# Attention's prologue moved into the last iterations of the embedding's block

### What does this kernel compute?

```python
h = tok(x)                                   # 8 x 1024 tokens, width 512
h = h + attn(layernorm(h))
h = h + ffn(layernorm(h))

def tok(ids):                                # table rows: 64 freq, 64 phase, 64 amp, 512 bias
    theta = 2 * pi * freq[ids] * t + phase[ids]
    wave = concatenate([amp[ids] * sin(theta), amp[ids] * cos(theta)])
    return wave @ W_proj.T + b_proj + token_bias[ids]

def attn(x):                                 # 16 heads of 32
    Q, K, V = (x @ w.T + b for w, b in ((q_w, q_b), (k_w, k_b), (v_w, v_b)))
    S = K @ Q.T * 32 ** -0.5                 # per head; rows i, columns j
    S = where(j > i, -inf, S) - (i - j)      # causal, linear decay
    return softmax(S) @ V @ o_w.T + o_b

def ffn(x):                                  # mixture of experts
    ...                                      # 32 experts, top 6, capacity 192, and a shared expert
```

### Which lines change?

The work of the prologue is done by the embedding's block. TensorE's projections ("leads" 0 to 11) start in iteration 7 and run between the transpositions of iteration 8; row scores start when the last hidden row is out. They use banks of the embedding (a projection bank `ps_wave[0]`, one set of four banks for row scores), where the prologue took row banks from a ring of six. The normalised rows of batch 0 are loaded earlier, and the tiles that both blocks need lie in memory that they share. The attention's block starts with step 0. Not shown: the views into the shared tiles, the semaphores and the renaming of tiles.

```diff
+LEAD_AT = {(7, 1): ((0, 0, 4),), (7, 3): ((1, 0, 4),), (7, 7): ((2, 0, 4),), (8, 0): ((3, 0, 4),), (8, 1): ((4, 0, 2),),
+           (8, 2): ((4, 2, 4),), (8, 3): ((5, 0, 2),), (8, 4): ((5, 2, 4),), (8, 5): ((6, 0, 2),), (8, 6): ((6, 2, 4),)}
+LEAD_TAKEN_AT = {(7, 5): (0, 2), (8, 0): (2, 3), (8, 1): (3, 4), (8, 3): (4, 5), (8, 5): (5, 6), (8, 7): (6, 7)}
+LEAD_TAKEN_LATE = 7
+MAXIMA_TURNED_BEFORE = 9
...
+        rows = [common.early_rows(), sb("rows1", [P, NT, NROW]), common.embed_rows()]
+        hidden = [sb(f"hidden{k}", [P, NT, D])[:] for k in range(2)] + [common.embed_hidden()]
...
+        row_banks = [*ps_hid, ps_wave[1]]
...
+        def lead_bank(n):
+            return ps_wave[n % 2 if n < 2 else 0]
...
+                if b == NB - 3:
+                    sp.wait_ge(hidden_done, NT * (NB - 2))
+                    sp.wait_ge(normed_out[0], 16)
+                    sp.dma_start(first[:, :, 0:HALF], dram["normed_t"][0, :, :, 0:HALF]).then_inc(common.normed_half_in, 16)
+                    sp.dma_start(first[:, :, HALF:T], dram["normed_t"][0, :, :, HALF:T]).then_inc(common.normed_in, 16)
+                    sp.dma_start(decay, io["c_decay"]).then_inc(decay_in, 16)
...
-                    sp.wait_ge(hidden_done, NT * (NB - 2))
-                    sp.wait_ge(normed_out[0], 16)
-                    first = common.normed_t()
-                    sp.dma_start(first[:, :, 0:HALF], dram["normed_t"][0, :, :, 0:HALF]).then_inc(common.normed_half_in, 16)
-                    sp.dma_start(first[:, :, HALF:T], dram["normed_t"][0, :, :, HALF:T]).then_inc(common.normed_in, 16)
+                    sp.wait_ge(hidden_done, NT * (NB - 1))
+                    for dst, name in ((before_f, "c_before"), (key_shift_f, "c_key_shift"), (max_cols_f, "c_max_cols")):
+                        sp.dma_start(dst, io[name]).then_inc(masks_in, 16)
...
+            def make_masks():
+                dve.wait_ge(masks_in, 16 * 3)
+                nc.vector.tensor_copy(ident_b, ident[:])
+                nc.vector.tensor_copy(before_b, before_f)
+                nc.vector.tensor_scalar(mask_b, before_f, NEG, None, ALU.mult)
+                nc.vector.tensor_copy(common.key_shift(), key_shift_f)
+                nc.vector.tensor_copy(max_cols, max_cols_f).then_inc(masks_made, 1)
+
+            def row_maxima(k):
+                if k == 0:
+                    dve.wait_ge(decay_in, 16)
+                    dve.wait_ge(row_max_reset, 1)
+                i, c, j0, width = row_shape(k)
+                at = T - P - i * P + j0
+                for h in range(HG):
+                    if h == N_UNUSED:
+                        dve.wait_ge(row_done, HG * k + 1)
+                    wait_apart(dve, row_full, HG * k + h + 1, passed)
+                    nc.vector.tensor_tensor_reduce(unused[:, (HG * k + h) % N_UNUSED, 0:width], row_banks[h][:, 0:width],
+                                                   decay[:, at:at + width], 1.0, NEG, ALU.add, ALU.max,
+                                                   row_max[:, i, h, c:c + 1]).then_inc(row_done, 1)
+
+            def maxima_of_half():
+
+                dve.wait_ge(masks_made, 1)
+                dve.wait_ge(row_done, HG * HALF_GROUPS)
+                tiles = slice(0, NT // 2)
+                cols = max_cols[:, tiles, :].rearrange("p i (h d) -> p i h d", d=HD)[:, :, :, 0]
+                nc.vector.tensor_tensor(cols, row_max[:, tiles, :, 0], row_max[:, tiles, :, 1], ALU.max).then_inc(max_done, 1)
...
+            for k in range(N_GROUPS):
+                if k == HALF_GROUPS:
+                    make_masks()
+                row_maxima(k)
+                if k == HALF_GROUPS:
+                    maxima_of_half()
...
+            def take_lead(n):
+
+                kind, half = PROJECTIONS[n % N_PROJ]
+                g, cols = n // N_PROJ, slice(half * HALF, (half + 1) * HALF)
+                act.wait_ge(lead_full, n + 1)
+                if kind == "v":
+                    act.wait_ge(hidden_done, NT * (NB - 1))
+                    if g == 1:
+                        act.wait_ge(masks_made, 1)
+                    nc.scalar.activation(values[g][:, half * NT // 2:(half + 1) * NT // 2, :],
+                                         lead_bank(n)[:].rearrange("p (t m) -> p t m", m=P),
+                                         ACT.Identity).then_inc(lead_free, 1)
+                else:
+                    if n == 0:
+                        act.wait_ge(hidden_out[2], 16 * 2)
+                    of_key, bias, scale = (0, common.q_b, SCALE) if kind == "q" else (1, common.k_b, 1.0)
+                    nc.scalar.activation(queries_keys[g][of_key][:, cols], lead_bank(n)[:], ACT.Identity,
+                                         bias=bias[:, g:g + 1], scale=scale).then_inc(lead_free, 1)
+
+            def take_row_shift():
+                act.wait_ge(maxima_full, 1)
+                nc.scalar.activation(row_shift[:, 0:HALF], ps_tr[0][:], ACT.Identity)
...
+                    for n in range(*LEAD_TAKEN_AT.get((b, t), (0, 0))):
+                        take_lead(n)
...
+            for n in range(LEAD_TAKEN_LATE, 2 * N_PROJ):
+                if n == MAXIMA_TURNED_BEFORE:
+                    take_row_shift()
+                take_lead(n)
...
+            def lead(n, c0, c1):
+
+                kind, half = PROJECTIONS[n % N_PROJ]
+                g, cols, bank = n // N_PROJ, slice(half * HALF, (half + 1) * HALF), lead_bank(n)
+                w = common.projections["qkv".index(kind)]
+                if c0 == 0:
+                    if n == 0:
+                        pe.wait_ge(common.normed_half_in, 16)
+                        for arrived in common.weights_in:
+                            pe.wait_ge(arrived, 16)
+                        pe.wait_ge(waves_t_done, 2 * NB)
+                    if n == 2:
+                        pe.wait_ge(common.normed_in, 16)
+                    wait_from_1(pe, lead_free, n if n > 2 else n - 1)
+                if kind == "v":
+                    for t in range(c0, c1):
+                        at = half * HALF + t * P
+                        for c in range(DC):
+                            mm = nc.tensor.matmul(bank[:, t * P:(t + 1) * P], first[:, c, at:at + P],
+                                                  w[:, c, g * P:(g + 1) * P], start=(c == 0), stop=(c == DC - 1))
+                else:
+                    for c in range(c0, c1):
+                        mm = nc.tensor.matmul(bank[:], w[:, c, g * P:(g + 1) * P], first[:, c, cols],
+                                              start=(c == 0), stop=(c == DC - 1))
+                if c1 == DC:
+                    mm.then_inc(lead_full, 1)
+
+            def row_scores(k):
+
+                i, c, j0, width = row_shape(k)
+                queries, keys = queries_keys[0]
+                if k == 0:
+                    pe.wait_ge(hidden_done, NT * NB)
+                    pe.wait_ge(lead_free, 2)
+                if k == 4:
+                    pe.wait_ge(lead_free, 4)
+                wait_from_1(pe, row_done, HG * k)
+                for h in range(HG):
+                    dims = slice(h * HD, (h + 1) * HD)
+                    nc.tensor.matmul(row_banks[h][:, 0:width], keys[dims, i * P:(i + 1) * P],
+                                     queries[dims, j0:j0 + width], start=True, stop=True).then_inc(row_full, 1)
+
+            def turn_maxima():
+                pe.wait_ge(max_done, 1)
+                pe.wait_ge(normed_t_done, NT * NB)
+                for i in range(NT // 2):
+                    mm = nc.tensor.matmul(ps_tr[0][:, i * P:(i + 1) * P], max_cols[:, i, :], ident_b, start=True, stop=True)
+                mm.then_inc(maxima_full, 1)
...
+                    if b == NB and t > 0:
+                        row_scores(t - 1)
+                    for n, c0, c1 in LEAD_AT.get((b, t), ()):
+                        lead(n, c0, c1)
                 if b > 0:
                     turn(b - 1, NT - 1)
+            for k in range(NT - 1, N_GROUPS):
+                if k == MAXIMA_TURNED_BEFORE:
+                    turn_maxima()
+                row_scores(k)
+                lead(k, 0, DC)
...
-            for dst, name in consts:
-                sp.dma_start(dst[:], io[name]).then_inc(consts_in, 16)
-            sp.dma_start(before_f, io["c_before"]).then_inc(consts_in, 16)
-            sp.dma_start(key_shift_f, io["c_key_shift"]).then_inc(consts_in, 16)
-            sp.dma_start(max_cols_f, io["c_max_cols"]).then_inc(consts_in, 16)
...
-            sp.wait_ge(dense_full, N_PROLOGUE)
...
-            for n, (kind, half) in enumerate(PROJECTIONS * 2):
-                if kind == "v":
-                    take_values(n // N_PROJ, half, dense(n))
-                else:
-                    take_projection(n // N_PROJ, kind, half, dense(n))
-            take_maxima(0, 0, dense(N_PROLOGUE - 1))
...
-            dve.wait_ge(consts_in, 16 * N_CONSTS)
```

(152 more changed lines are left out.)

### Where does the old version spend its time?

The page is one execution under the profiler, slowest core; times in us unless marked ns, Lnnn a source line. Parts: engine busy times, 40 slices in busy tenths (PEclk is TensorE's granted clock), DMA queues, the critical chain, the costliest instruction groups (busy, mean ns, idle before and its releaser), DMA issues. The chain is left out here.

```text
span 3573.7 us, 61644 instructions
## 1 busy us (share of the span) xinstructions
PE 3211.0 (90%) x20366; PEld 1661.6 (46%) x20366; DVE 2111.2 (59%) x5862; ACT 1218.6 (34%) x2823; POOL 1669.2 (47%) x924
## 2 busy tenths in 40 slices
PE   4567999999999999999999999999999998787997
PEld 2333434444444444444444444444444444355775
DVE  6853344466646664666466646664666467655655
ACT  3661333333333332333233323333333233311111
POOL 5740345355435553555355535553555356543332
PEclk8878999999999999999999999999999998878999
DMA  5872300112121101010101010101010100206996
GB/s 178 307 267 63 108 31 1 45 48 79 52 75 34 37 14 57 16 37 13 55 19 37 13 55 19 37 13 55 19 37 13 54 19 13 77 1 184 258 256 146
DMA packets 123825, 253.64 MB, mean 71 GB/s; under 512 B 38844, under 2 KB 41532, under 8 KB 121072
## 3 DMA queue, kind: packets, MB, share of 16 engines
q1 hardware_dynamic: 79168, 200.36, 16.8%
q0 software_dynamic: 44048, 49.26, 5.4%
q10 hardware_dynamic: 288, 0.00, 0.0%
HBM read 144.61 MB, written 202.16 MB: 97 GB/s over the span
## 5 line engine op out<-in xcount | busy, mean ns | idle before, releaser
L979 POOL TENSOR_TENSOR a_first_probs<-a_first_probs,a_probs 128x2048 f32<-128x2048 f32 (+2 forms) x256 | 950.3, 3712 | 936.8 <-ACT a_probs L1064 845.1
L1234 DVE CUSTOM_DVE_ANT_0 a_unused<-a_ps_ring,a_work 128x512 bf16<-128x512 f32 (+3 forms) x1536 | 779.1, 555 | 818.1 <-PE a_ps_ring L1574 814.0
L1064 ACT ACTIVATE a_probs<-a_ps_ring 128x512 f32<-128x512 f32 (+3 forms) x1280 | 508.4, 473 | 373.5 <-PE a_ps_ring L1608 266.8
L1598 PE MATMUL a_ps_ring<-a_k_t,a_q_t 32*128 32x512 f32 (+3 forms) x3072 | 434.1, 535 | 87.3 <-DVE a_row_max L1234 64.3
L1574 PE MATMUL a_ps_ring<-a_q_t,a_k_t 32*128 32x512 f32 (+3 forms) x3072 | 389.1, 545 | 14.5 <-DVE a_row_max L1234 12.5
L990 POOL DMA_INDIRECT d_slots<-a_rows,a_place_i x349 | 347.1, 994 | 78.8 <-issue 70.7
L986 POOL TENSOR_TENSOR a_attn_t<-a_attn_t,a_sum_inv 128x512 f32<-128x512 f32 x64 | 81.9, 1280 | 483.6 <-DVE a_sum_inv L1249 483.5
L1598 PEld LDWEIGHTS a_ps_ring<-a_k_t,a_q_t 32*128 32x128 f32 x3072 | 153.8, 184 | 288.2 <-issue 128.3
L1574 PEld LDWEIGHTS a_ps_ring<-a_q_t,a_k_t 32*128 32x128 f32 x3072 | 144.0, 188 | 281.8 <-issue 255.4
L1621 PE MATMUL a_ps_heads<-a_probs,a_values 128*32 128x512 f32 (+3 forms) x2560 | 265.6, 488 | 0.0
L1562 PE MATMUL a_ps_dense<-a_work,a_q_w 128*128 128x512 f32 x512 | 242.0, 616 | 16.4 <-PEq L142 7.5
(11 more groups left out here) (284 smaller groups left out, 4364.4 us busy)
## 6 DMA issues: line engine op xcount, KB each, us to landing
d_hidden<-e_hidden SPq DMA_DIRECT2D x7, 2048.0 KB, 8.2
d_normed_t<-e_normed_t SPq DMA_DIRECT2D x7, 2048.0 KB, 12.2
a_work<-d_normed_t SPq DMA_DIRECT2D x7, 2048.0 KB
a_hidden<-d_hidden SPq DMA_DIRECT2D x56, 256.0 KB, 2.8
out<-a_hidden SPq DMA_DIRECT2D x56, 256.0 KB
d_slots<-a_rows SPq DMA_DIRECT2D x32, 408.8 KB, 5.9
x_rows<-d_slots SPq DMA_DIRECT2D x32, 408.8 KB
x_w_gate<-w_gate SPq DMA_DIRECT2D x16, 512.0 KB
```

Of the source, the lines that this page charges most:

```text
L979: nc.gpsimd.tensor_tensor(total_of, total_of, probs_of(m)[:, :, 0:width], ALU.add).then_inc(added, 1)
L1064: nc.scalar.activation(probs_of(m)[:, h, 0:width], score_bank(m, h)[:, 0:width], ACT.Exp).then_inc(exp_done, 1)
L1234: nc.vector.tensor_tensor_reduce(unused[:, (HG * k + h) % N_UNUSED, 0:width], row_bank(k, h)[:, 0:width], decay[:, at:at + width], 1.0, NE ...
L1598: nc.tensor.matmul(score_bank(m, h)[:, 0:width], q_t[st.g][dims, j * P:(j + 1) * P], k_t[st.g][dims, i0:i0 + width], start=True, stop=False)
```

### What were the times without the change?

| | |
|---|---|
| median of 3 runs | 3523.21 us (3518.63 to 3529.84) |
| span of the profiled execution | 3573.7 us |
| TensorE busy | 3211.0 us (90%) |
| VectorE busy | 2111.2 us (59%) |
| ScalarE busy | 1218.6 us (34%) |
| GpSimd busy | 1669.2 us (47%) |

### Did it help?

The kernel now needs 1.2% less time.

The kernel took 3479.3 us after the change (median of 4 runs, 3476.11 to 3491.25) against 3523.57 us before (3518.63 to 3529.84). The ratio is 0.9878, with a 95% interval of 0.9862 to 0.9894: faster by 1.2%, or by 37 to 49 us.

What follows compares the result with a forecast made beforehand. It took TensorE as the prologue's longest engine, not full; leads to 248 us, tiles 274, five more rounds 298, slower clock 302, block change about 5 put first scores near 306 instead of 342, hence 3487 us, range 3473 to 3504.

Steps and rivals of the forecast that it cites:

- a gain of 36 us: Start of the first scores in attention's first step: near 306 us instead of 342.
- TensorE has room in the embedding's last iterations: Embedding's last two iterations: TensorE busy 9.5 of 20 us around the block change, at half the clock, so prologue work fits.
- waits of 2.2 us for the maxima: Old prologue: row scores wait 2.22 us for VectorE to free banks, as four 0.69 us maxima stand between two rounds.
- iteration 7 is not free: Embedding's iteration before the last: TensorE already 13.8 us of 20 busy, so projections 0 and 1 lengthen it about 6.5 us.
- The sum: Moved prologue: two leads end at 248, seven tiles with masks at 274, five more rounds at 298, slower clock at 302.
- the 4 us: Moved prologue: 4 us allowed for lower clock stretches, taking its end from 298 to 302 us.
- the block change takes about 5 us: Between embedding and attention: transfers long done by then, so the change should take about 5 us.
- the 306 forecast: Attention's first step: first scores start near 306 us, after the prologue's end at 302 and a block change of about 5.
- The clock: TensorE in the prologue: projections take 3.7 us at full clock, 4.66 where it dropped; 4 us allowed for lower clock stretches.
- the loop over batches is unchanged: Loop over batches after the prologue: claimed unchanged, no size given.
- The strongest way to end slower: Embedding's end: projections stall every tile, row scores run in series with maxima, low clock holds; about 3535 us, slower 0.03.

### Why was the prediction right, and where its account was not?

The forecast was a gain of 36 us, to 3487 us, with a range of 3473 to 3504; the kernel took 3479.3 us, a ratio of 0.9878 (0.9862 to 0.9894). What moved is the start of the first scores. Counted from the start of the embedding's iteration 7 it came 37.4 us earlier. Another 3.0 us lie behind it, where the stretch up to the load of batch 1's rows took 131.86 us in place of 134.85. The rest of the 44 us between the medians lies within the interval, 37 to 49 us.

**The main cause is that TensorE waits much less in this stretch, 12.3 us in place of 37.7, and the reordering of row scores and projections gives more of that than the overlap with the embedding.** Counted from the start of iteration 7 to the first scores:

| kernel | us | TensorE busy | idle | granted clock |
|---|---|---|---|---|
| before | 122.96 | 85.27 | 37.69 | 0.85 |
| new order, old place | 104.85 | 80.00 | 24.85 | 0.87 |
| new place behind iteration 8, old order | 110.66 | 83.13 | 27.53 | 0.88 |
| new place and new order | 93.81 | 77.85 | 15.96 | 0.92 |
| the same, overlapped with iteration 8 only | 85.63 | 73.95 | 11.68 | 0.98 |
| the full change | 85.55 | 73.24 | 12.31 | 0.98 |

Step by step: the place gives 122.96 - 110.66 = 12.3 us, the order 110.66 - 93.81 = 16.9 us (18.1 us when done in the old place), the overlap 93.81 - 85.55 = 8.3 us, together 37.4. The overlap was only measured on top of the other two; what it gives in the old order is not shown. The device times put the place higher: 3526.0 us before, 3508.1 with the place alone (17.9 us, interval 13 to 26), 3489.4 with place and order (18.7 us more), 3480.9 with the overlap in iteration 8 (8.5 us more), and 3509.4 with the order alone (16.6 us).

- **That TensorE has room in the embedding's last iterations.** This was the reason given for the gain, and it is the step that failed as an account: on top of place and order, the overlap gives 8.3 of 37.4 us. The room was read from the 20 us from 240, with 9.5 us busy; but of the 10.5 idle us in them 7.5 are the block change itself, and in the last iteration proper TensorE was busy 9.1 of 15.5 us. The prediction put the gain on the move and did not separate the order, though it had seen waits of 2.2 us for the maxima and priced the new rounds, a row score and a projection, at 4.8 us without such waits. One row score per projection lets four maxima of 0.69 us run behind 3.7 us of projection; two row scores in a row do not. Changing that order in the old prologue cut the waits between its rounds from 12.5 to 2.2 us.
- **That iteration 7 is not free, and two projections lengthen it by about 6.5 us.** Right, and a little more than put. From the start of its first to that of its last projection of waves it grew from 13.4 to 20.4 us, by 7.1 us, about what the two cost (3.60 us each). With nothing placed in iteration 7 the stretch took 85.63 us, with it 85.55.
- **The sum: the two projections ahead of the last iteration's tiles end at 248, its tiles at 274, five more row scores and projections with 4 us for lower clock stretches at 302.** Measured 250.0, 275.7 and 302.8, in a trace that reached iteration 7 1.1 us earlier. The 2 us of the first are a wait of 2.06 us for ScalarE to empty the one bank that the two share. In place of the 4 us, one projection at a granted clock of 0.68 took 1.7 us more than at full clock, and the wait for the maxima ahead of it 2.17 us.
- **That the block change takes about 5 us.** The term mis-sized most: 1.09 us, of which the first 0.6 are ScalarE emptying the last projection's bank. The embedding's last store is issued at 276 us, 27 us ahead of the end, so no store is left to wait for. Before, the last store was issued at 251 us, the block ends with a wait for its stores, and the first projection started at 257.9. The two stores, before and after:

```profile
251.00 0.93 SPq L232 DMA_DIRECT2D d_normed_t<-e_normed_t  x1
```

```profile
276.34 0.55 SPq L319 DMA_DIRECT2D d_normed_t<-e_normed_t  x1
```

  With the old order behind iteration 8 the wait at the change was 2.85 us, most of it for VectorE's last maxima, and with only the order changed in the old prologue, which stands behind the change, 7.46 us. That the first scores, at 303.85 us, came within 3 us of the 306 forecast (302 and 5 make 307) is partly luck: the stages ahead ended up to 2 us late, and the change was 4 us shorter.
- **The clock.** The prediction priced the work at full clock, with 4 us more for slower stretches, and did not name the clock as a part of the gain. It is one: 12.0 of the 37.4 us are shorter matmuls, while the granted clock of the stretch rose from 0.85 to 0.98. On the whole it rose as idle time was removed, though not row by row: with the order alone it was 0.87 at 24.85 us idle, with the place alone 0.88 at 27.53. Of the overlap's 8.3 us, 4.6 are shorter matmuls and 3.7 idle time. No run changed the clock by itself, so its part is read from busy times and not isolated. The Trainium skill, on the page "TensorE: Matmul & The Clock Gate", section "What's actually happening", says that the throttled state is the default and that activity releases it; the first and the last row of the table agree, with 0.85 at 31% idle time and 0.98 at 14%.
- **That the loop over batches is unchanged.** Its stretch from the load of batch 1's normalised rows to that of batch 7's took 2094.7 us after the change, and 2086.1 to 2097.6 us in the four traces with part of the change; 2097.6 is that of the kernel before with only its prologue's order changed. The one trace of the kernel before has 2119.4 us, in an execution 50 us longer than the median.
- **The strongest way to end slower**, that projections stall the embedding at every tile and the single set of row banks runs in series with the maxima, did happen in small: waits for the maxima of 0.79, 2.63, 0.41 and 2.17 us in iteration 8 and right behind it. Their 6.0 us are less than half of the 12.5 us of such waits before.

### What carries over to other kernels?

Before moving a prologue into the block ahead of it, look at what its engine waits for inside it: an order that puts long independent work behind each short producer may give half of the gain in place, by changing one loop. Work that runs across a block's end is worth more than its own overlap, since it covers the stores that the block change waits for. Put work into an iteration whose limiting engine is another one (here the last, with ScalarE busy 14.6 of 15.5 us), and leave alone the iteration in which the moved work's own engine is nearly full (here TensorE, busy 12.7 of 15.5 us).

### What was not expected of the hardware?

The masks' two casts of 128x1024 values take 0.69 us each when the work runs behind iteration 8, and 1.76 us in the full change. VectorE's timeline in the full change, then GpSimd's, then VectorE's with the work behind iteration 8 and the new order:

```profile
264.11 1.76 DVE L456 CAST a_spread<-a_spread 128x1024 bf16<-128x1024 f32 x1
265.80 1.76 DVE L457 CAST a_spread<-a_spread 128x1024 bf16<-128x1024 f32 x1
```

```profile
264.03 1.30 POOL L334 TENSOR_TENSOR e_hidden<-e_hidden,e_b_out 128x512 f32<-128x512 f32 x1 [3.79 <-ACT e_normed L542]
265.73 1.27 POOL L334 TENSOR_TENSOR e_hidden<-e_hidden,e_b_out 128x512 f32<-128x512 f32 x1 [0.41 <-ACT e_normed L542]
```

```profile
276.36 0.69 DVE L455 CAST a_spread<-a_spread 128x1024 bf16<-128x1024 f32 x1
276.96 0.69 DVE L456 CAST a_spread<-a_spread 128x1024 bf16<-128x1024 f32 x1
```

In the full change each cast starts just behind an addition on GpSimd of 1.3 us and ends well after it; without GpSimd at work they are 1.07 us shorter, each. In the run without projections in iteration 7, where the additions stand likewise, the casts took 1.77 and 1.78 us; in the other four traces GpSimd is idle beside them and they took 0.69 us. The pair costs 2.1 us more on VectorE, ahead of the round of maxima for which TensorE then waits 2.63 us. The Trainium skill, on the page "SBUF — State Buffer", section "Who interferes with whom", says that such copies and casts on VectorE can take a pair of ports that GpSimd uses too, and that the later of the two blocks until the other is done. The traces agree so far that the casts are long only where GpSimd's additions run, by 1.07 us where some 1.2 us of the addition were left; no run moved the additions alone.
